# One more chunk of hidden units ahead of the second product in a dense expert, and a GpSimd subtraction behind VectorE's first split

**Profile.** How to read it: one execution, slowest core, us unless ns; L and a number is a source line. 1 busy time by engine, 2 the same in 40 slices (tenths; PEclk the granted TensorE clock), 3 DMA queues, 4 the chain that set the end, 5 groups by cost and what they waited for, 6 DMA issues and landing times.

```text
span 371.6 us, 6982 instructions
## 1 busy us (share of the span) xinstructions
PE 350.1 (94%) x2310; PEld 308.1 (83%) x2310; DVE 269.7 (73%) x594; ACT 185.4 (50%) x473; POOL 165.7 (45%) x204
## 2 busy tenths in 40 slices
PE   8899999999999999998998996999999999999895
PEld 8798988979898988886555555899998999999784
DVE  2832344879578575866777997857788999997976
ACT  1565555556556565555362211342344777676531
POOL 4542246762744556646101400634652344446843
PEclk9999999999999999999999996998999999999999
DMA  8970052288990000060003003000236376474222
GB/s 300 414 221 3 1 197 84 113 273 230 338 330 3 3 0 3 2 226 0 2 3 111 1 3 113 0 6 30 87 105 239 116 238 208 149 255 143 68 75 71
DMA packets 30334, 44.21 MB, mean 119 GB/s; under 512 B 3824, under 2 KB 25056, under 8 KB 30304
## 3 DMA queue, kind: packets, MB, share of 16 engines
q1 hardware_dynamic: 29344, 41.18, 33.4%
q0 software_dynamic: 960, 2.64, 2.3%
HBM read 33.78 MB, written 10.04 MB: 118 GB/s over the span
## 4 chain that ended last, share of the span: by engine, by line
PE 65%; DVE 22%; issue 5%; ACT 4%; POOL 2%; DVEq 0%; ACTq 0%; POOLq 0%
PE psum L1081 18%; PE psum L1002 16%; PE psum L1220 4%; PE psum L986 4%; PE psum L1260 4%; PE psum L1245 4%; PE psum L1038 3%; PE psum L1206 3%; DVE h_hi L2146 3%; DVE h_lo L2148 3%; PE psum L932 2%; PE psum L1139 2%; DVE w_lo L2131 1%; PE psum L975 1%; POOL rs L1423 1%
## 5 line engine op out<-in xcount | busy, mean ns | idle before, releaser
L1637 DVE TENSOR_TENSOR patch_lo<-psum,patch_hi 126x384 fp32r<-126x384 f32 x72 | 31.9, 484 | 55.0 <-ACT patch_hi L683 55.0
L1002 PE MATMUL psum<-conv_hi,patch_hi 126*128 126x258 f32 x180 | 54.0, 300 | 0.0
L1540 POOL TENSOR_TENSOR w_lo<-w_raw,w_hi 128x512 fp32r<-128x512 f32 x23 | 32.3, 1405 | 45.8 <-ACT w_hi L837 45.7
L1433 POOL TENSOR_TENSOR redsum<-redsum,cen 128x258 f32<-128x258 f32 x32 | 25.7, 803 | 60.6 <-ACT cen L693 60.6
L1002 PE MATMUL psum<-conv_hi,patch_lo 126*128 126x258 f32 x180 | 51.1, 284 | 0.0
L1002 PE MATMUL psum<-conv_lo,patch_hi 126*128 126x258 f32 x180 | 50.9, 283 | 0.0
L1002 PEld LDWEIGHTS psum<-conv_lo,patch_hi 126*128 126x128 f32 x180 | 34.2, 190 | 0.0
L1002 PEld LDWEIGHTS psum<-conv_hi,patch_hi 126*128 126x128 f32 x180 | 34.1, 189 | 0.0
L1002 PEld LDWEIGHTS psum<-conv_hi,patch_lo 126*128 126x128 f32 x180 | 34.0, 189 | 0.0
L722 ACT ACTIVATE kv<-psum 128x512 f32<-128x512 f32 x36 | 21.6, 599 | 24.0 <-PE psum L1081 24.0
L693 ACT ACTIVATE cen<-psum 128x258 f32<-128x258 f32 x36 | 13.9, 387 | 39.1 <-PE psum L1002 39.1
(11 more groups left out here) (336 smaller groups left out, 1027.6 us busy)
## 6 DMA issues: line engine op xcount, KB each, us to landing
w_raw<-in_L_ffn_W_dram SPq DMA_DIRECT2D x14, 1024.0 KB, 5.4
lines<-in_x_dram SPq DMA_DIRECT2D x6, 1764.0 KB, 8.1
x_rows<-zeros SPq DMA_DIRECT2D x1, 3770.0 KB, 20.9
y_rows<-zeros SPq DMA_DIRECT2D x1, 3072.0 KB, 23.2
x_block<-x_rows SPq DMA_DIRECT2D x6, 260.0 KB, 4.4
y_rows<-y_block SPq DMA_DIRECT2D x4, 256.0 KB, 5.9
out_dram<-h SPq DMA_DIRECT2D x5, 128.0 KB, 1.7
conv_raw<-in_L_tok_conv_w_dram SPq DMA_DIRECT2D x1, 588.0 KB, 3.9
```

Of the source, the lines that this page charges most:

```text
L1002: last = nc.tensor.matmul(dst, p, w, start=(m == 0), stop=(m == len(passes) - 1))
L1433: nc.gpsimd.tensor_tensor(redsum[:, w % 2, :], redsum[:, w % 2, :], cen[:, t % CEN_RING, :], ALU.add).then_inc(red_summed, 1)
L1540: nc.gpsimd.tensor_tensor(lo(u), raw, hi(u).bitcast(F32), ALU.subtract).then_inc(pool_lo_done, 1)
L1637: V.tensor_tensor(patch_lo[0:K, t % 2, a:b, :], psum[0:K, PATCH_BANK[(2 * t + g) % 3], 0:(b - a) * P].rearrange("p (k t) -> p k t", t=P), ...
```

**Starting point.**

| | us |
|---|---|
| median of 3 runs (lowest to highest) | 373.39 (371.66 to 373.88) |
| profiled execution: its own time | 373.63 |
| profiled execution: span | 371.6 |
| stretch 246.7 to 282.0 us (the dense expert): TensorE matmul busy | 34.4 of 35.3 |
| same stretch: VectorE busy | 27.8 |
| same stretch: GpSimd busy | 15.6 |
| same stretch: ScalarE busy | 12.0 |

**Reference program.**

```python
gate_scores = softmax(einsum('btc,ce->bte', x, Wg) + bg, axis=-1)
h = relu(einsum('btc,ech->bteh', x, W1) + b1)
expert_out = einsum('bteh,ehc->btec', h, W2) + b2
topk_scores, topk_idx = top_k(gate_scores, 2)
top_probs = softmax(topk_scores, axis=-1)
out = sum(take_along_axis(expert_out, topk_idx[..., None], axis=2) * top_probs[..., None], axis=2)
```

**Change tried.** TensorE's queue had the order hidden(0), hidden(1), ranking of the tokens, outer(0), hidden(2), outer(1), ..., hidden(7), outer(6), transposes of the first block, outer(7). It becomes hidden(0), hidden(1), ranking, hidden(2), outer(0), hidden(3), outer(1), ..., hidden(7), outer(5), outer(6), transposes of the first block, outer(7). The transpose of the gates stays behind outer(2). GpSimd's first subtraction of a weight (`split_low(1, 1, 0)`) waits until VectorE has finished its first split (`h_split` at 1); it was free to start once ScalarE had made the high part.

```diff
             hidden(0)
-            for j in range(1, J):
-                hidden(j)
-                if j == 1:
-                    rank_tokens()
-                outer(j - 1)
-                if j == 3:
+            hidden(1)
+            rank_tokens()
+            for j in range(2, J + 1):
+                if j < J:
+                    hidden(j)
+                outer(j - 2)
+                if j == 4:
                     pe.wait_ge(gates_done, 1)
                     pe.wait_ge(rows_found, 1)
                     nc.tensor.transpose(psum[0:T * E, GATE_BANK, 0:P], gates.rearrange("p t e -> p (t e)"), ident[:]
@@
                 nc.gpsimd.tensor_tensor(lo(u), raw, hi(u).bitcast(F32), ALU.subtract).then_inc(pool_lo_done, 1)
 
+            pool.wait_ge(h_split, 1)
             split_low(1, 1, 0)
             pool.wait_ge(rows_found, 1)
             pool.wait_ge(x_cleared, 16)
```

**Estimate beforehand.** TensorE was taken to bound the dense expert. 0.8 (first wait) + 0.7 (clock) - 0.3 (late row numbers) gave about 1.2 us less, so 372.2 us, range 370.2 to 374.2.

**Outcome.** The kernel needs nearly the same time, 0.35% less.

| | us |
|---|---|
| before, median of 14 runs (lowest to highest) | 372.2 (371.42 to 374.43) |
| after, median of 14 runs (lowest to highest) | 371.2 (370.07 to 372.37) |
| ratio of after to before, 95% interval | 0.9965 (0.995 to 0.9979) |
| profiled execution after: its own time, span | 371.13, 369.1 |

The kernel is faster by 0.35%, about 1.3 us (0.8 to 1.9): within 1%, and clear of noise.

What follows compares the result with a forecast made beforehand.

Steps and rivals of the forecast that it cites:

- The first wait: Ahead of outer(0): TensorE's 0.78 us idle for VectorE's first low part goes, as hidden(2) fills it.
- The clock: Behind that hole: the granted clock's dip, costing up to 1.7 us, may go; a little under one half, about 0.7 us.
- The charge of 0.3 us for late row numbers: GpSimd's subtraction over VectorE's find_rows may delay row numbers by up to 0.6 us and outer(1) by 0.3.
- Later splits have more room, as each is needed one chunk later: Dense expert's later splits: more room than before, each needed one chunk later; no size given.
- The limit by the first block: TensorE's transposes at 277.78: blocks land 1.8 us earlier; with rows 0.6 us late, a gain above 1.2 us becomes a wait.

**Why the prediction was right, and which of its terms were not.**

**The main cause.** The change takes two waits of TensorE for VectorE's splits out of the start of the dense expert and costs one small wait later: ranking and first product together take 1.02 us less, the next chunk and the second product 0.54 less, and the stage 1.33 less. Two profiles of executions without a fall of the granted clock in this stage, one of each kernel, give it from the starts of TensorE's groups (us, difference of neighbouring starts):

| | before | after | difference |
|---|---|---|---|
| ranking, and what is idle behind it | 2.29 | 1.37 | -0.92 |
| outer(0) | 1.90 | 1.80 | -0.10 |
| hidden(2), and what is idle behind it in the kernel before | 2.27 | 1.84 | -0.43 |
| outer(1) | 1.90 | 1.79 | -0.11 |
| outer(5), and what is idle behind it in the kernel after | 1.79 | 2.23 | +0.44 |
| outer(6) | 1.79 | 1.90 | +0.11 |
| transposes of the block, and what is idle behind them | 0.64 | 0.35 | -0.29 |
| sum | | | -1.30 |

The stage from the first matmul of hidden(0) to that of the next block falls from 32.64 to 31.31 us, by 1.33. From that same first matmul to the end of the span it is 370.2 - 246.16 = 124.04 us before and 369.1 - 246.43 = 122.67 after, 1.37 less, so all of it reaches the end. The measured ratio of 0.9965 is 1.3 us (0.8 to 1.9). The forecast of 372.2 us was 1.2 us below the 373.39 of the first three runs; over 14 runs the kernel before took 372.2 and the changed one 371.2, so the step was met and the level was not, by 1 us.

**The first wait: right.** The prediction had outer(0) wait 0.78 us for VectorE's first low part, and had hidden(2) fill that hole. With the wait put back into the new order, ahead of hidden(2), the kernel took 372.2 us against 372.79 before (ratio 0.9994, 0.9974 to 1.0015), while the new order without it, and with GpSimd's start as before, took 371.03 (0.9953, 0.9935 to 0.9971). The stage with the wait was 32.25 us, 0.94 longer than that of the changed kernel. So that wait carries most of the gain. The variant with it also had more executions with a low clock (below), so its time does not weigh the wait by itself; the stage does, in a profile at full clock. The wait comes from GpSimd's subtraction of 1.5 us lying over VectorE's low part, which takes 1.78 us beside it and 0.82 without: with GpSimd's subtraction moved behind the low part and nothing else changed, it took 0.83 and outer(0) did not wait. By the Trainium skill, "SBUF — State Buffer", section "SBUF: two separate sides", GpSimd and a VectorE operation with two SBUF inputs contend for one shared pair of ports, and whoever comes second is blocked until the other is done; the trace agrees, as the low part began at 251.06 us and lost 0.96 us, and GpSimd's subtraction, begun at 250.62, still ran for 1.1 us from there, the same within 0.2 us.

**The clock: forecast too large, and not there each time.** The prediction read a fall of the granted clock from the one profile it had (0.58 over 254 to 258 us), took its cost as up to 1.7 us and, with a chance of a little under one half that the change removes it, gave it 0.7 us of the sum. A second profile of the same kernel had 1.00 in that stretch, with the same wait of 0.78 us ahead of it. Its stage is 32.64 us against 33.56 with the fall: the fall costs the stage 0.92 us net, since a slower TensorE also waits less (its second wait of 0.36 us is gone there). And it comes only in some executions. A mean clock of 0.991 or less was in 18 of 68 executions of the kernel before, and in 3 of 12 of the kernel with the wait put back; in kernels without that idle time behind the ranking it was in 4 of 60 (the changed kernel 0 of 14, GpSimd's wait alone 1 of 12, the order alone 2 of 10, the hole filled with unused matmuls 1 of 24). So such executions come more often with the idle time. The mean of an execution does not tell where the clock fell: the first profile of the kernel before had a lower clock in another stretch too (0.77 over 220 to 235 us, 0.89 in its second profile). Taking each such execution at 0.92 us, the clock is worth 18/68 x 0.92 = 0.24 us on average. Taking it by the times, where those 18 executions of the kernel before had a mean of 373.65 us and the other 50 of 372.38, it is 18/68 x 1.27 = 0.34 us. Both are estimates. No run shows this share by time: with the hole filled by three unused matmuls the ratio was 0.9998 (0.9981 to 1.0016), and by seven, 1.0012 (0.9998 to 1.0025). The seven left the stage of their profile as long as it was (32.63 us); if they did so in the other executions too, a gain of more than 0.1 us from the clock is outside that interval.

**The second wait: missed.** The kernel before also waits 0.36 us ahead of outer(1), because VectorE's second split stands behind find_rows (its search for each token's row), which stands behind the slow first low part. With the transition of the engine it is 0.5 us. The profile that the prediction used does not show it, since there the slow clock delayed TensorE past it. With GpSimd's wait alone the first wait went and the second grew to 0.80 us, and the stage was 32.14 us, only 0.50 shorter; its time, with a ratio of 0.9967 (0.9949 to 0.9985), is not told apart from that of the whole change, so this rests on the stage of one execution each. It is TensorE's order, one more chunk ahead, that removes the second one.

**The charge of 0.3 us for late row numbers: did not come.** The prediction had GpSimd's moved subtraction delay VectorE's search for the rows by up to 0.6 us. The subtraction now lies over find_rows (251.63 to 252.92 us), and the row DMAs start 255.24 - 246.43 = 8.81 us into the stage, against 255.46 - 246.16 = 9.30 before: earlier, as find_rows itself begins earlier. Its first operations read PSUM or set constants and took no longer (within 0.02 us); the one with two SBUF inputs took 0.34 us instead of 0.23, and ended 0.08 us behind the subtraction. By the Trainium skill, "SBUF — State Buffer", section "SBUF: two separate sides", a VectorE operation takes the shared pair when it has two SBUF inputs or runs in a mode that uses both ports; the times above agree with that, but no run tried it by itself.

**Later splits have more room, as each is needed one chunk later: wrong at one place.** The cast of the split for outer(6) took 2.80 us instead of 0.49 behind GpSimd's two last subtractions, and outer(6) waited 0.27 us, which with the pauses around it adds 0.55 us (the 0.44 and 0.11 of the table). With the first wait put back into the new order the same cast took 2.82 us and outer(6) waited 0.29; with the order alone GpSimd's two subtractions also followed each other at once, but fell beside VectorE's split of a weight, which took 3.18 us, and outer(6) did not wait. In the kernel before these two were apart (270.59 and 272.50 us) and fell beside other work of VectorE. At outer(7), on the other hand, the split was done early (275.42 us for a start at 275.86; before, 276.85 for 276.91), which saved 0.29 us.

**The limit by the first block: right in kind.** The prediction said that the block fetched back from DRAM would become the limit if the gain was larger or the rows later. With the order alone the transposes waited 0.86 us for the block from DRAM. In the changed kernel the row DMAs began 8.81 us into the stage instead of 9.30, the block's loads 24.89 instead of 26.58, and there was no wait. So GpSimd's wait does its part too: it brings the rows earlier.

So the forecast of 1.2 us less (measured 1.3) was 0.8 for the first wait, 0.7 for the clock and -0.3 for late row numbers. The traces have 1.0 for the first wait (0.92 and 0.10, with TensorE's slower restart), 0.5 for the second, 0.3 at outer(7), -0.55 for the new wait and its restart at outer(6), and 0.2 to 0.3 for the clock by the two estimates, which no run shows. Without the clock these make the 1.3 us of the stage; with it they make 1.5 to 1.6, still inside 0.8 to 1.9. That the forecast's sum came so near is in part luck: it lacked the second wait and outer(7), 0.8 us together, had the first wait 0.2 too small and charged 0.3 for late row numbers that did not come, and against that stand a clock term 0.4 to 0.5 us too large and the 0.55 us of the new wait.

**What to carry to other kernels.**

A stretch at the lower clock hides waits: where the profile has one, look at a second execution before the stage is sized, and price the fall as the difference of two stages and not as the lost cycles. A wait that is taken away at one product often stands again at the next, where the same engine's queue feeds it; running the producer one chunk further ahead removes both, while only moving the colliding operation removed 0.5 of 1.3 us of the stage (one profile each; the times do not tell the two apart). And a longer distance moves where two engines meet: look at where their operations fall in the new order.

**What the runs showed of the hardware that was not expected.**

Two GpSimd subtractions that followed each other at once kept a VectorE cast waiting for both: issued 0.09 us behind the first, it ended 0.36 us behind the second, 2.80 us for work of 0.49.

The clock's fall behind the ranking (1.5 us of thin matmuls) and 0.8 us of idle time came and went between executions of the same kernel; the profiled execution with the hole put back had both and kept 1.00.

Seven unused fp32 matmuls of 128 columns showed as 14 in the trace and kept TensorE 1.57 us from their first start to the next product's, three as 6 and 0.93 us.
